# Two array tiles of 64 columns in place of four of 32 for a recurrent kernel's side matmuls and half of its state matmuls

## The chip, the cores and the metric

One core of a Trainium2 chip. The metric is device time in microseconds of the whole program, as the median of several runs; lower is better. The core's engines are TensorE (PE; its weight loads are listed apart as PEld), VectorE (DVE), ScalarE (ACT), GpSimd (POOL) and SyncE (SP, which issues the DMAs).

## The reference

Two layers, each added to its input. The first is an adapter layer whose low-rank weights (rank 8) are made per batch entry from a conditioning vector. The second is a gated recurrence over 256 time steps. Shapes: x is 32 x 256 x 256 (batch, time, features), all float32.

```python
# layer 0: a1, b1, a2, b2 (B, D, 8) come from the conditioning vector
u   = einsum('btd,bdr->btr', x, a2)
mid = gelu(x @ base_down + einsum('btr,blr->btl', u, b2))
v   = einsum('blr,btl->btr', b1, mid)
x   = x + x + mid @ base_up.T + einsum('bkr,btr->btk', a1, v)     # x + (x + out)

# layer 1: a recurrence, h starts as the conditioning vector
def step(h, z_t):
    gate  = sigmoid(h @ Wh.T + z_t @ Wz.T + b)
    h_new = tanh(h * (1 - alpha) + gate * z_t)
    return h_new
x = x + all h_new over time
```

## The kernel before

Features lie on partitions, in C = 2 chunks of 128; tokens lie along columns, time-major, batch inner. The 256 time steps are cut into NBLK = 16 blocks of TB = 16 steps, so a block has TOK = 512 token columns, and one step has B = 32 columns.

A step of the recurrence goes around four engines. `step` (TensorE, L356) multiplies the recurrent weights `wT` with the last state: `gate_h(0, 0)` and `gate_h(1, 0)` (L368, L369; output chunks 0 and 1, input chunk 0, called "h's first chunk" here) once the first half of the state is there, then `gate_h(0, 1)` and `gate_h(1, 1)` (L371, L372, "h's second chunk") once the second half is. They add into the banks `pre_gate`, where bias and z's part lie already. `gate_tanh` (ScalarE, L498) reads each output chunk, `scan` (VectorE, L603) combines gate, z and leaked state, `state_tanh` (ScalarE, L505) writes the new state `h_all`, and `leak_h` (VectorE, L594) prepares the next leak term.

Layer 0 of later blocks, and z's part of the gates of the next block, are TensorE's side work. `side_work(s, n)` (L299) is called behind `step(n, s)`, so the order on TensorE's queue is written out by hand: h's first chunk, h's second chunk, side work of step s, h's first chunk of the next step. In a full block side work is, by s: 0, two projections (`project_hid`, L230) and 256 columns of `up_base`; 1, 256 + 320 columns of `up_base`; 2, 192 + 384; 3, an adapter product (`up_adapter`, two products of 256) and 64; 4, 64 + 512; 5, an adapter product and 32 columns of `gate_z`; 6, two projections (`project_x`) and 256 columns of `gate_z`; 7, 224 + 352 columns of `gate_z`; 8, 9, 11 and 12, 512 columns of `down_base` and 32 of `gate_z`; 10, an adapter product and 32 of `gate_z`; 13, an adapter product; 14 and 15, 512 columns of `gate_z` each. Block 0 has four more products of 256 columns of `gate_z` (behind steps 0, 2, 5 and 6). Block 14 has no `project_x`, `down_base` or `down_adapter`, and `keep_busy` (256 columns) behind steps 8 to 13 instead; the last block has `keep_busy` behind each step and nothing else.

Each such product has 128 input rows and 128 output features. `in_tiles` (L238) issues it as NQ = 4 matmuls of 32 output features in four column tiles of the array; `whole` (L246) as a single one of 128. `whole` is used in the prologue only. `project` (L210) makes the rank-8 products: four matmuls of 32 output rows (4 batch entries x 8) over 64 columns for each input chunk, each with other weights and other columns, so each in a tile of its own. A float32 matmul shows in the profile as two passes, each with a weight load and a matmul: a call of `in_tiles` is 8 pairs of a load and a matmul, a full block's 31 side calls are 248 pairs, its four groups of projections 64, and its 16 steps of h 512.

VectorE's and ScalarE's own side work (masks, sums, outputs, gelus, biases) is issued between the parts of the recurrence. SyncE's queue loads x and stores the output of each block; its order is not touched.

Of the kernel before, what the change touches and what calls it, by code (L numbers as in the profile page):

```python
# [10 lines left out]
P = 128  # L11
# [6 lines left out]
def build(nc, x, cond, small, Wt, up, down_in, w1_in, W2, out):  # L18
# [13 lines left out]
    NQ = BG // QB  # L32
    assert C == 2 and G == 2 and NBLK >= 6

    with ExitStack() as ctx:
        def sb(name, shape, dt=F32):
            return ctx.enter_context(nc.sbuf_tensor(name, shape, dt))
# [50 lines left out]
        h_all = sb("h_all", [P, 2, C, TB, B])  # L88
# [117 lines left out]
        def _(pe):  # L206
# [28 lines left out]
                        pe.wait_ge(z_made, 4 * n)  # L235
                project(1, hid, g, v_made, bnk)

            def in_tiles(out_cols, weights, src, start=False, stop=False):  # L238

                for j in range(NQ):  # L240
                    rows = slice(j * P // NQ, (j + 1) * P // NQ)
                    mm = pe.matmul(out_cols[rows], weights[:, rows], src, start=start, stop=stop,  # L242
                                   skip_group_check=True, tile_position=(0, j * P // NQ))
                return mm

            def whole(out_cols, weights, src, start=False, stop=False):  # L246
# [12 lines left out]
            def up_base(n, m, k, t0=0, t1=TOK, how=in_tiles):  # L259

                if n > 0 and k == 0 and t0 == 0:

                    if m == 1:
                        pe.wait_ge(z_made, 4 * n)
                        pe.wait_ge(hid_made, 4 * (n + 1))
                    else:
                        pe.wait_ge(v_masked, 2 * (n + 1))
                return how(mlp[m][:, t0:t1], upT[:, k, m * P:(m + 1) * P], hid[:, k, t0:t1],
                           start=(k == 0 and t0 == 0))

            def adapter(rows, bank, src, m, groups, how=in_tiles):
                for g in groups:
                    mm = how(by_batch(bank[:, :])[:, :, g * BG:(g + 1) * BG], rows[:, g, m * P:(m + 1) * P],
                             src[:, g, :, :, :].rearrange("p s j b -> p s (j b)"), stop=(g == G - 1))
                return mm

            def down_adapter(n, m, banks=mlp, how=in_tiles):
                pe.wait_ge(u_masked, 2 * (n + 1))
                adapter(b2T, banks[m], u_sb, m, range(G), how).then_inc(mid_made, 1)
# [76 lines left out]
            def step(n, s):  # L356
                t = TB * n + s
                if t == 0:
                    return
                before, last = ((t - 1) // TB) % 2, (t - 1) % TB  # L360

                def gate_h(m, k, stop=False):

                    return in_tiles(pre_gate[n % 2][m][:, s * B:(s + 1) * B], wT[:, k, m * P:(m + 1) * P],
                                    h_all[:, before, k, last, :], stop=stop)

                pe.wait_ge(h_made, 2 * (t - 1) + 1)
                gate_h(0, 0)  # L368
                gate_h(1, 0)  # L369
                pe.wait_ge(h_made, 2 * t)  # L370
                gate_h(0, 1, stop=True).then_inc(gate_ready[0], 1)  # L371
                gate_h(1, 1, stop=True).then_inc(gate_ready[1], 1)  # L372
# [383 lines left out]
```

## Time and profile before

| | |
|---|---|
| median of 3 runs | 433.42 us (432.39 to 435.32) |
| the profiled execution | 432.01 us, its span 430.3 us |
| TensorE matmuls busy | 380.4 us (88%), 13,292 of them |
| TensorE weight loads busy | 221.0 us (51%), 13,292 of them |
| VectorE busy | 285.6 us (66%) |
| ScalarE busy | 208.1 us (48%) |
| granted TensorE clock | full over the whole span |
| DMA | 28.44 MB, of it 1.70 MB on the instruction queue |

The span is the time from the first to the last instruction. A matmul's end is modelled and matmuls overlap, so TensorE's busy share says little of how full it is. A row of the timeline merges like instructions that stand together: start, length of the stretch that they cover, their count, and in brackets the idle time of the engine ahead of it with what ended it. "issue" there is a wait for nothing that the profile shows.

### The profile page before, as it was taken

To read this page: it belongs to the slowest core of one execution; us is meant where nothing else is said; L and a number is where in the kernel's file an instruction comes from. 1 tells how busy PE (TensorE), PEld (TensorE's weight loads), DVE (VectorE), ACT (ScalarE), POOL (GpSimd) and SP (SyncE) were. 2 spreads that over 40 slices of the span, in tenths; PEclk is the share of its full clock that TensorE was granted. 3 is DMA by queue.
4 is the path that set the end of the run, shared out by engine and by line. 5 is a ranking of instruction groups with operands and counts; after the bars stand their busy time and mean duration, and the time that the engine had idled before them with its cause. 6 is when DMAs were issued, how large, how long until landed. Compare 5 with 4: busy or idle time off the path is not lost.

```text
span 430.3 us, 29242 instructions
## 1 busy us (share of the span) xinstructions
PE 380.4 (88%) x13292; PEld 221.0 (51%) x13292; DVE 285.6 (66%) x1239; ACT 208.1 (48%) x1160; POOL 3.0 (1%) x10
## 2 busy tenths in 40 slices
PE   5989999988999888998898999899889899998875
PEld 3436655544555644555465555555455455544332
DVE  2133676766777766777676777777667676767775
ACT  2022445454545545464454546454554545455453
POOL 2000000000000000000000000000000000000000
PEclk9999999999999999999999999999999999999999
DMA  7970121020202011020201102020201102000001
GB/s 282 424 305 6 49 65 40 6 78 27 78 30 78 29 35 46 29 78 29 77 30 34 69 10 78 29 78 29 77 30 38 57 16 79 29 29 29 29 29 52
DMA packets 13323, 28.44 MB, mean 66 GB/s; under 512 B 1264, under 2 KB 9616, under 8 KB 12176
## 3 DMA queue, kind: packets, MB, share of 16 engines
q1 hardware_dynamic: 13200, 26.58, 17.5%
q8 instruction: 104, 1.70, 1.7%
q14 instruction: 19, 0.16, 0.1%
HBM read 18.19 MB, written 8.39 MB: 62 GB/s over the span
## 4 chain that ended last, share of the span: by engine, by line
PE 81%; issue 9%; DMA 4%; ACT 2%; DVE 2%; SPq 1%; DVEq 0%
PE pre_gate L242 38%; PE mlp L242 37%; DMA w<-in_W 4%; PE mlp L215 4%; DVE pre L603 2%; PE mlp L248 1%; ACT h_all L505 1%; ACT pre L498 1%; SPq L151 1%; PE pre_gate L400 0%; PE pre_gate L248 0%; SPq L143 0%; DVE u_sb L569 0%; DVE adapt L664 0%; SPq L162 0%
## 5 line engine op out<-in xcount | busy, mean ns | idle before, releaser
L603 DVE TENSOR_TENSOR_SCAN pre<-zp,pre 128x64 f32<-128x64 f32 x512 | 123.0, 283 | 102.7 <-ACT pre L498 102.5
L242 PEld LDWEIGHTS pre_gate<-h_all,wT 128*32 128x32 f32 x8160 | 112.4, 110 | 110.4 <-ACT h_all L505 79.2
L242 PE MATMUL pre_gate<-h_all,wT 128*32 128x32 f32 x8160 | 142.0, 200 | 30.6 <-issue 22.6
L498 ACT ACTIVATE pre<-pre_gate 128x32 f32<-128x32 f32 x512 | 71.6, 182 | 124.8 <-PE pre_gate L242 116.9
L505 ACT ACTIVATE h_all<-pre 128x32 f32<-128x32 f32 x512 | 96.2, 197 | 64.9 <-DVE pre L603 64.9
L594 DVE SCALAR_TENSOR_TENSOR pre<-h_all,leak_col,zp 128x32 f32<-128x32 f32 x510 | 107.1, 254 | 8.7 <-ACT h_all L505 2.3
L242 PE MATMUL pre_gate<-zp,wT 128*32 128x32 f32 (+3 forms) x1384 | 94.8, 333 | 4.0 <-issue 3.9
L242 PE MATMUL mlp<-xT,down 128*32 128x512 f32 (+1 forms) x624 | 74.9, 535 | 0.7 <-issue 0.6
L242 PE MATMUL mlp<-hid,upT 128*32 128x256 f32 (+4 forms) x960 | 70.0, 381 | 2.1 <-issue 2.0
L242 PEld LDWEIGHTS pre_gate<-zp,wT 128*32 128x32 f32 x1384 | 44.5, 110 | 46.3 <-issue 39.6
L242 PE MATMUL mlp<-v_sb,a1T 128*32 128x256 f32 x512 | 36.3, 381 | 0.6 <-issue 0.5
L242 PEld LDWEIGHTS mlp<-hid,upT 128*32 128x32 f32 x960 | 26.8, 110 | 8.4 <-issue 4.1
L242 PE MATMUL mlp<-u_sb,b2T 128*32 128x256 f32 x448 | 30.3, 381 | 0.0
L577 DVE SCALAR_TENSOR_TENSOR zp<-xT,mlp 128x256 f32<-128x256 f32 x64 | 26.0, 409 | 5.7 <-PE mlp L242 5.7
L587 DVE TENSOR_TENSOR yT<-zp,h_all 128x256 f32<-128x256 f32 (+2 forms) x66 | 26.2, 399 | 0.2 <-ACT h_all L505 0.2
L491 ACT ACTIVATE pre_gate<-small_sb 128x256 f32<-128x256 f32 x60 | 22.9, 382 | 0.0
L487 ACT ACTIVATE hid<-mlp 128x256 f32<-128x256 f32 x60 | 22.5, 379 | 0.6 <-PE mlp L248 0.6
L242 PEld LDWEIGHTS mlp<-v_sb,a1T 128*32 128x32 f32 x512 | 15.4, 111 | 7.2 <-issue 2.4
L242 PEld LDWEIGHTS mlp<-xT,down 128*32 128x32 f32 x624 | 13.8, 111 | 2.6 <-issue 2.6
L242 PEld LDWEIGHTS mlp<-u_sb,b2T 128*32 128x32 f32 x448 | 12.7, 111 | 4.8 <-issue 0.5
L569 DVE TENSOR_TENSOR v_sb<-mlp,mask 128x256 f32<-128x256 f32 x30 | 12.4, 412 | 0.1
L215 PE MATMUL mlp<-xT,adapt 128*32 128x64 f32 x448 | 9.9, 222 | 1.9 <-issue 1.9
(66 smaller groups left out, 112.9 us busy)
## 6 DMA issues: line engine op xcount, KB each, us to landing
xT<-in_x SPq DMA_DIRECT2D x16, 512.0 KB, 4.7
w<-in_W SPq DMA_DIRECT2D x8, 1024.0 KB, 15.8
out<-yT SPq DMA_DIRECT2D x31, 256.0 KB, 2.8
wT<-in_Wt SPq DMA_DIRECT2D x1, 512.0 KB, 10.9
down<-in_down SPq DMA_DIRECT2D x1, 256.0 KB, 2.7
w<-in_w SPq DMA_DIRECT2D x1, 256.0 KB, 5.3
upT<-in_up SPq DMA_DIRECT2D x1, 256.0 KB, 15.0
out<-yT SPq DMA_DIRECT2D x1, 160.0 KB, 2.2
```

The costliest lines, as they stand in the source:

```text
L151: sp.dma_start(w2[:, i, k, :, :].rearrange("p g n -> p (g n)"), W2[QS[i], k]).then_inc(s_w2[i][k], 16)
L215: mm = pe.matmul(bnk[j * QB * R:(j + 1) * QB * R, c0 + g * TB * QB:c0 + (g + 1) * TB * QB] .rearrange("p (s b) -> p s b", s=TB), adapt[:, ...
L242: mm = pe.matmul(out_cols[rows], weights[:, rows], src, start=start, stop=stop, skip_group_check=True, tile_position=(0, j * P // NQ))
L487: act.activation(hid[:, m, half_of(half)], banks[m][:, half_of(half)], ACT.Gelu).then_inc(hid_made, 1)
L491: act.activation(pre_gate[n % 2][m][:, half_of(half)], cols[:, 4, m:m + 1].broadcast_to([P, HALF]), ACT.Copy).then_inc(bias_set, 1)
L498: act.activation(gl[c][:, :, 0], pre_gate[n % 2][c][:, s * B:(s + 1) * B], ACT.Tanh, scale=0.5).then_inc(gate_out, 1)
L505: act.activation(h_all[:, n % 2, c, s, :], pre[c][:, :, 1], ACT.Tanh, scale=0.5).then_inc(h_made, 1)
L569: dve.tensor_tensor(dst[:, g, :, :, :], bnk[:, c0 + g * TB * QB:c0 + (g + 1) * TB * QB] .rearrange("p (s o b) -> p s o b", s=TB, o=1).broa ...
L577: dve.scalar_tensor_tensor(zp[:, n % 2, m, half * SH:(half + 1) * SH, :, 1].rearrange("p s b -> p (s b)"), xT[:, n % 2, m, half_of(half)], ...
L587: dve.tensor_tensor(yT[:, c, s0 * B:s1 * B], zp[:, n % 2, c, s0:s1, :, 1].rearrange("p s b -> p (s b)"), h_all[:, n % 2, c, s0:s1, :].rear ...
L594: dve.scalar_tensor_tensor(gl[c][:, :, 1], state, leak_col[:, c:c + 1], zp[:, n % 2, c, s, :, 1], ALU.mult, ALU.add).then_inc(gate_ready[c ...
L603: dve.tensor_tensor_scan(pre[c].rearrange("p b j -> p (b j)"), zp[:, n % 2, c, s, :, :].rearrange("p b j -> p (b j)"), gl[c].rearrange("p ...
```

## The change

`in_tiles` takes the number of column tiles as an argument, and its default is now two tiles of 64 output features instead of four of 32. h's second chunk asks for four tiles, h's first chunk for two. `project` is as before (four tiles of 32), and so is `whole`. Every other caller of `in_tiles` (`up_base`, the adapter products, `gate_z`, `down_base` from block 2 on, `keep_busy`) takes the default. Columns, weights, sums, waits and the order of the calls stay.

```diff
-            def in_tiles(out_cols, weights, src, start=False, stop=False):
-
-                for j in range(NQ):
-                    rows = slice(j * P // NQ, (j + 1) * P // NQ)
+            def in_tiles(out_cols, weights, src, start=False, stop=False, tiles=2):
+
+                for j in range(tiles):
+                    rows = slice(j * P // tiles, (j + 1) * P // tiles)
                     mm = pe.matmul(out_cols[rows], weights[:, rows], src, start=start, stop=stop,
-                                   skip_group_check=True, tile_position=(0, j * P // NQ))
+                                   skip_group_check=True, tile_position=(0, j * P // tiles))
                 return mm
...
                     return in_tiles(pre_gate[n % 2][m][:, s * B:(s + 1) * B], wT[:, k, m * P:(m + 1) * P],
-                                    h_all[:, before, k, last, :], stop=stop)
+                                    h_all[:, before, k, last, :], stop=stop, tiles=2 if k == 0 else 4)
```

## Rows read from the trace of the kernel before

**Rows 1.** The page: span, busy time of TensorE, ScalarE's bias pieces.

```profile
span 430.3 us, 29242 instructions
...
PE 380.4 (88%) x13292; PEld 221.0 (51%) x13292; DVE 285.6 (66%) x1239; ACT 208.1 (48%) x1160; POOL 3.0 (1%) x10
...
L491 ACT ACTIVATE pre_gate<-small_sb 128x256 f32<-128x256 f32 x60 | 22.9, 382 | 0.0
```

**Rows 2.** Timeline, ScalarE: gate tanhs (start, length, engine, line, names, count, idle before).

```profile
42.23 0.18 ACT L498 ACTIVATE pre<-pre_gate 128x32 f32<-128x32 f32 x1 [3.03 <-PE pre_gate L242]
...
419.89 0.27 ACT L498 ACTIVATE pre<-pre_gate 128x32 f32<-128x32 f32 x2 [0.39 <-PE pre_gate L242]
...
426.42 0.28 ACT L498 ACTIVATE pre<-pre_gate 128x32 f32<-128x32 f32 x2 [0.39 <-PE pre_gate L242]
```

**Rows 3.** Timeline of one step, 205.0 to 205.7, several narrow windows.

```profile
205.04 0.20 ACT L505 ACTIVATE h_all<-pre 128x32 f32<-128x32 f32 x1
205.11 0.34 PE L242 MATMUL pre_gate<-h_all,wT 128*32 128x32 f32 x16
...
205.29 0.33 PE L242 MATMUL pre_gate<-h_all,wT 128*32 128x32 f32 x16
205.44 0.40 PE L242 MATMUL mlp<-u_sb,b2T 128*32 128x256 f32 x4
...
205.41 0.60 PEld L242 LDWEIGHTS mlp<-u_sb,b2T 128*32 128x32 f32 x16
205.44 1.05 PE L242 MATMUL mlp<-u_sb,b2T 128*32 128x256 f32 x16
205.62 0.28 ACT L498 ACTIVATE pre<-pre_gate 128x32 f32<-128x32 f32 x2 [0.39 <-PE pre_gate L242]
```

**Rows 4.** Waits, recurrence (first row), last block (others): us, times, longest.

```profile
PEld pre_gate L242 <- issue: 68.0, 166, 1.7
...
PEld pre_gate L242 <- ACT h_all L505: 12.7, 15, 0.8
ACT pre L498 <- PE pre_gate L242: 5.8, 15, 0.4
```

**Rows 5.** Timeline, weight loads behind a wait for "issue".

```profile
201.44 0.17 PEld L242 LDWEIGHTS pre_gate<-h_all,wT 128*32 128x32 f32 x9 [0.79 <-issue]
```

**Rows 6.** Instruction transfers and engines' busy time, 60 to 400 us.

```profile
q8 instruction: 90, 1.47, 1.8%
...
60.00:400.00 340.00, 306.38 (x11500) 180.74 (x11491) 241.01 (x1063) 176.51 (x1008) 0.00 (x0) 1.00 0.15 46
```

**Rows 7.** Timeline, prologue: last matmuls of one tile width, first loads of another.

```profile
14.56 1.02 PE L248 MATMUL pre_gate<-xT,down 128*128 128x512 f32 x2
...
15.51 0.12 PEld L400 LDWEIGHTS pre_gate<-w,hidT 128*32 128x32 f32 x3 [0.76 <-issue]
...
16.40 1.04 PE L400 MATMUL pre_gate<-w,hidT 128*32 128x512 f32 x8
17.37 0.30 PEld L248 LDWEIGHTS pre_gate<-xT,down 128*128 128x128 f32 x2 [0.84 <-issue]
...
37.91 0.59 PE L248 MATMUL pre_gate<-u_sb,b2T 128*128 128x256 f32 x2
...
38.43 0.18 PEld L242 LDWEIGHTS pre_gate<-small_sb,wT 128*32 128x32 f32 x10 [0.33 <-issue]
```

**Rows 8.** Timeline, one pass of a whole-width matmul over 512 columns.

```profile
11.52 0.59 PE L248 MATMUL mlp<-xT,down 128*128 128x512 f32 x1
```

**Rows 9.** Timeline, passes of 32 columns: four tiles, then whole width, narrow windows.

```profile
203.81 0.25 PE L242 MATMUL pre_gate<-h_all,wT 128*32 128x32 f32 x5
...
203.81 0.28 PE L242 MATMUL pre_gate<-h_all,wT 128*32 128x32 f32 x9
...
11.95 0.30 PE L392 MATMUL pre<-cT,w 128*128 128x32 f32 x2
...
11.95 0.42 PE L392 MATMUL pre<-cT,w 128*128 128x32 f32 x3
```

## The prediction

> **What bounds the kernel now.** I read the page first. Its busy shares [rows 1] make TensorE look like the bound, but a matmul's end is modelled and its neighbours overlap it, so that share decides nothing. The recurrence does. The timeline of the last block [rows 2] shows ScalarE's pair of gate tanhs start at 419.89 and, five steps later, at 426.42: a step of 1.306 us (6.53 over 5). One such step in detail [rows 3]: h's first chunk begins at 205.11, behind the first state tanh; the second at 205.29, 0.05 behind the second state tanh (205.04 + 0.20); the gate tanhs at 205.62; then scans, state tanhs and the next step's first chunk. From the second chunk's start to the next first chunk's start is 1.306 - 0.18 = 1.13 us, and side work must fit in there.
>
> The whole recurrence does not run at that pace. The first gate tanh is at 42.23, those of the last step at 426.42 [rows 2]: 384.2 us for 255 steps, where 255 x 1.306 is 333.1. So 51.1 us are excess; some 1.7 of them are block 0's four extra half-width gate matmul groups (4 x 0.43). What is the rest? The table of waits has TensorE waiting for "issue", for nothing the profile shows, in stretches up to 1.7 us, and in the last block not once: that table's two longest rows there are the chain's own waits, 15 of each [rows 4]. An example [rows 5]: nine loads of h's last matmuls come 0.79 us late, at 201.44. The table of transfers explains it: between 60 and 400 us, 90 instruction transfers of 16 KB for 11,500 matmuls, each with a weight load: 128 pairs per transfer, one each 3.78 us [rows 6]. At the 1.306 pace a block of 16 steps, 824 pairs by the code, would want one each 20.9 x 128/824 = 3.25 us. The last block wants 40 pairs a step, so one each 4.2 us, and has no such waits. I read the excess as TensorE starved of instructions.
>
> **What the change removes.** A call of in_tiles issues 4 instead of 8 pairs. Per block: h's 512 pairs become 384, the 31 side calls' 248 become 124, projections keep 64. 824 becomes 572, and at any step above 1.31 us a transfer is wanted each 4.7 us or later. That covers the 3.78, so I take the fetch waits as gone: -49.4 us. Bounds: nothing gone (0) to all.
>
> **Streaming costs nothing either way.** A pass of 256 columns takes 0.217 us for four tiles (four passes 1.05, one 0.40 [rows 3]); one of 512 columns takes twice that, 0.43, for a single whole-width matmul (two passes 1.02, one 0.59 [rows 7, 8]). So two tiles stream as fast as either. Small passes are different, since loads set their pace. h's groups of four 32-column matmuls follow each other by 0.03 us (0.25, then 0.28 with the next four [rows 9]); whole-width loads of 128 columns pace theirs by 0.12 (0.30, then 0.42 with one more [rows 9]). The trace has no 64-column load: its pace lies between 0.03 and 0.12. Four times the columns add 0.08 to 0.09, so a column costs 0.8 to 0.9 ns, and I take 0.03 + 32 x 0.85 = 0.058.
>
> **What it adds: changes of tile width.** The trace has no change between 64 and 32 columns, only between 32 and whole width, in the prologue [rows 7]. There the first load of the new width never runs ahead. It comes 0.07 us before the modelled end of the last matmul of the old: 17.37 against 16.40 + 1.04; 15.51 against 14.56 + 1.02; 38.43 against 37.91 + 0.59. So from 32 to whole and back, behind 256 and 512 columns. Within one width the next loads run far ahead (205.41, where that chunk's modelled end is 205.62 [rows 3]). In array time: the last of the two passes begins at 37.91 + 0.217, its last column goes in at 38.34, and the load follows at 38.43, a gap of 0.09 us; plus a load no longer hidden (at 0.85 ns a column 0.027 for 32 columns, about 0.053 for 64). Bounds for 64 against 32: no gap at all, or this one. I take this one, the nearest row.
>
> The Trainium skill ("TensorEngine Tiling (Array Packing)", Key Properties) states that changing the tiling mode, and not just the tile, drains TensorE, and lists 128x64 and 128x32 as separate configurations. By that rule the sum below holds; were it only for whole width, the first rival's would.
>
> **The new step where the chain decides.** The first chunk, from its first load: the modelled end was at +0.34 [rows 3]. Four groups at 0.058 and a longer first load, less two tile offsets, make it about +0.43. The second chunk is in another width, so its load starts at +0.36, where it now starts at +0.18 by the state tanh. From there all is as before: 1.13 + 0.356 = 1.483 us.
>
> **The new step where TensorE decides.** From the second chunk's first load: its modelled end +0.33 [rows 3], next width's load +0.26, loaded +0.31; side work S; then the first chunk in the same width, without a gap, its last matmul 0.18 behind side's end, modelled end +0.20, less 0.07. Together 0.62 + S. S by the code, in passes (512 columns 0.43, others by columns, 32 or 64 columns 0.058, a projection's pass 0.056): 0.86 after s = 13, 14, 15; 0.88 after s = 0 and 6 (projections stay in four tiles, so the one change comes later in the step); 0.97 to 0.98 after the other eleven. That side work just fitted the old 1.13 - 0.15. Now it is 3 x 1.483 + 2 x 1.50 + 11 x 1.593 = 24.97 us a full block, against 24.3 before ((384.2 - 19.6)/15).
>
> **Sum.** 14 full blocks 349.6; block 14 24.4 (steps 0 to 5 and 7 as before, 1.50 + 6 x 1.593, the other nine on the chain); last block 15 x 1.483 = 22.2; block 0's extras 1.7: 397.9 us against 384.2, so +13.7. Or by parts: -49.4 of fetch waits, +63.1 of longer steps. The prologue ends in two-tile work with 32-column passes, eight groups at 0.058 against 0.03: +0.2. The end behind the last gate tanh (3.8 us) is untouched. DVE's and ScalarE's side pieces lie inside longer steps and cost nothing; if that cover went they would show as ScalarE queueing, 0.38 us a piece [rows 1]. The profiled execution took 432.0 us, its span 430.3 [rows 1]; so 432.0 + 13.9 = 445.9, call it 446. The median of the runs, 433.4, lies 1.4 above that execution; by the starvation reading that is fetch time varying, which the new kernel has none of, so I don't add it. 446 is 2.9% above the median.
>
> **Rivals.** (a) No drain between 64 and 32 columns: other side. The first chunk's last group begins at +0.053 + 3 x 0.058, and the second chunk's first column goes in one load (0.027 + 0.005) later, at about +0.257, where it now does at 0.18 + 0.027. That makes 1.306 + 0.05 = 1.36 us on the chain; TensorE's own sum loses two gaps and two bare loads, 0.62 - 0.26 + S, 1.34 at most, so all steps take 1.36. 255 x 1.36 + 1.7 = 348.5, less 384.2: -35.7, and 396 us. For it: no row has this pair of widths. Against: three changes of the other pair behave alike, in both directions. The full sum crosses no change where the gap is 0.06 us instead of 0.09 (13.7 us over 15 blocks, 0.91 us, by 27 gaps a block that lie on the path: two in each of eleven steps, one in each of five). (b) A drain of half the size between neighbours: second chunk's load at +0.31, 1.44 on the chain, 0.53 + S for TensorE: about 23.7 a block and 426 us. (c) The fetch waits do not go, because instructions come late for another reason than their number: with half of them left 446 + 25 = 471. Against: the last block, with 40 pairs a step, has none. (d) The change doing nothing measurable needs gain and cost to cancel within 1%, 429 to 438 us.
>
> **Numbers.** Full drain 0.70, with its own range of 438 to 455 (0.03 us a step, the unseen 64-column load, is 8 us); (a) 0.15 at 396; (b) 0.10 at 426; (c) 0.05. Leaving out (a) and (c), the range is 415 to 458. About 1% is what a measurement of this kernel can tell from no change. Faster by over 1%: (a), most of (b) and a sliver of the forecast, 0.25. Within 1%: 0.09. Slower: 0.66.
>
> **What would show it.** Right: gate tanhs of the last block 1.48 us apart; "issue" waits of 0.5 us and more gone; the first chunk's end 0.07 behind the second chunk's first load, even with the second state tanh long over; side work's first load 0.26 behind the second chunk's; TensorE instruction transfers down by some 30%, from 104 to about 73. Wrong: second-chunk loads still 0.18 or at most 0.24 behind the first's, which is rival (a), and the forecast falls with that one term.

## The result, and the profile after

| | before | after |
|---|---|---|
| median | 434.37 us (432.39 to 439.89, 4 runs) | 448.82 us (448.65 to 449.64, 4 runs) |
| span of the profiled execution | 430.3 us | 446.9 us |
| TensorE pairs of load and matmul | 13,292 | 9,272 |
| instruction transfers of 16 KB | 104 | 72 |

The changed kernel takes 1.0352 times as long as the kernel before (95% interval 1.0305 to 1.0399). The forecast was 446 us, 2.9% above the median of 433.4 that it started from. Note the spread too: 7.5 us between the runs of before, 1.0 us between those of after.

The page of the changed kernel, against [rows 1]:

```profile
span 446.9 us, 21202 instructions
...
PE 433.4 (97%) x9272; PEld 278.0 (62%) x9272; DVE 284.0 (64%) x1239; ACT 208.0 (47%) x1160; POOL 3.0 (1%) x10
...
q8 instruction: 72, 1.18, 1.1%
```

The recurrence's two ends and its pace in the last block, ScalarE's timeline, against [rows 2]:

```profile
42.57 0.18 ACT L498 ACTIVATE pre<-pre_gate 128x32 f32<-128x32 f32 x1 [3.22 <-PE pre_gate L242]
...
437.09 0.27 ACT L498 ACTIVATE pre<-pre_gate 128x32 f32<-128x32 f32 x2 [0.56 <-PE pre_gate L242]
...
443.02 0.28 ACT L498 ACTIVATE pre<-pre_gate 128x32 f32<-128x32 f32 x2 [0.56 <-PE pre_gate L242]
```

Four steps take 5.93 us, so one takes 1.483 where it took 1.306. ScalarE waits 0.56 us for TensorE's gates in each, and waited 0.39. The recurrence from first to last gate tanh takes 400.5 us (384.2 before).

One step of a full block, the one behind which an adapter product stands alone (s = 13 of block 9), several narrow windows, against [rows 3]:

```profile
291.03 0.22 PEld L242 LDWEIGHTS pre_gate<-h_all,wT 128*32 128x32 f32 x16
291.29 0.14 PEld L242 LDWEIGHTS mlp<-u_sb,b2T 128*64 128x64 f32 x2
...
291.91 0.38 ACT L505 ACTIVATE h_all<-pre 128x32 f32<-128x32 f32 x2 [0.27 <-DVE pre L603]
292.16 0.31 PEld L242 LDWEIGHTS pre_gate<-h_all,wT 128*64 128x64 f32 x8 [0.24 <-ACT h_all L505]
292.21 0.38 PE L242 MATMUL pre_gate<-h_all,wT 128*64 128x32 f32 x8
...
292.51 0.19 PEld L242 LDWEIGHTS pre_gate<-h_all,wT 128*32 128x32 f32 x12
...
292.78 0.67 PE L242 MATMUL pre_gate<-zp,wT 128*64 128x512 f32 x2
292.78 0.20 PEld L242 LDWEIGHTS pre_gate<-zp,wT 128*64 128x64 f32 x4
```

h's second chunk (32 columns wide) loads at 291.03, the side work's first load of 64 columns follows at 291.29: +0.26, as worked out. The next first chunk loads at 292.16, +1.13. Both state tanhs are over at 291.91 + 0.38 = 292.29, yet the second chunk loads only at 292.51, which is 0.355 behind the first chunk's load and 0.08 before that chunk's modelled end (292.21 + 0.38). Nothing but the width holds it: the drain of [rows 7] holds between 64 and 32 columns too. The Trainium skill's statement in "TensorEngine Tiling (Array Packing)", Key Properties, that a change of tiling mode drains TensorE, agrees with this 0.355.

The table of waits (engine, line, what it waited for: us, times, longest), against [rows 4], and the instruction transfers and engines between 60 and 400 us, against [rows 6]:

```profile
ACT pre L498 <- PE pre_gate L242: 141.1, 257, 3.2
...
PEld pre_gate L242 <- issue: 32.7, 115, 0.3
```

```profile
q8 instruction: 61, 1.00, 1.2%
...
60.00:400.00 340.00, 340.00 (x7754) 223.95 (x7750) 231.96 (x1030) 171.11 (x978) 0.00 (x0) 1.00 0.14 44
```

No wait for "issue" in the recurrence's line is longer than 0.3 us; before, the longest was 1.7. What is left of them are gaps between loads while a long matmul streams. 61 transfers in 340 us, one each 5.6 us, are well below what the fetch can do. So one limit went and another came.

### The profile page after: what moved, and what is told of

It is laid out like the page before. It is cut to its first block, busy times and chain, and to the rows that moved or that the text cites. A ratio compares the mean times of both kernels' runs of the same rounds, so it can differ in the third digit from the quotient of the medians.

```text
span 446.9 us, 21202 instructions
## 1 busy us (share of the span) xinstructions
PE 433.4 (97%) x9272; PEld 278.0 (62%) x9272; DVE 284.0 (64%) x1239; ACT 208.0 (47%) x1160; POOL 3.0 (1%) x10
## 4 chain that ended last, share of the span: by engine, by line
PE 89%; DMA 4%; ACT 2%; DVE 2%; SPq 1%; issue 1%; DVEq 0%
PE pre_gate L242 44%; PE mlp L242 40%; DMA w<-in_W 4%; PE mlp L215 3%; DVE pre L603 2%; PE mlp L248 1%; ACT h_all L505 1%; ACT pre L498 1%; SPq L151 1%; PE pre_gate L400 0%; PE pre_gate L248 0%; SPq L143 0%; DVE u_sb L569 0%; DVE adapt L664 0%; SPq L162 0%
## 5 line engine op out<-in xcount | busy, mean ns | idle before, releaser
L242 PEld LDWEIGHTS pre_gate<-h_all,wT 128*64 128x64 f32 x6120 | 143.9, 119 | 77.2 <-ACT h_all L505 64.2
L242 PE MATMUL pre_gate<-h_all,wT 128*64 128x32 f32 x6120 | 165.9, 207 | 4.1 <-ACT h_all L505 3.6
L242 PE MATMUL pre_gate<-zp,wT 128*64 128x32 f32 (+2 forms) x692 | 90.2, 347 | 0.0
L242 PE MATMUL mlp<-xT,down 128*64 128x512 f32 (+1 forms) x312 | 74.7, 557 | 0.0
L242 PEld LDWEIGHTS pre_gate<-zp,wT 128*64 128x64 f32 x692 | 43.5, 136 | 42.9 <-issue 32.3
L242 PE MATMUL mlp<-hid,upT 128*64 128x256 f32 (+3 forms) x480 | 67.7, 392 | 0.0
L242 PE MATMUL mlp<-v_sb,a1T 128*64 128x256 f32 x256 | 34.4, 391 | 0.0
L242 PEld LDWEIGHTS mlp<-hid,upT 128*64 128x64 f32 x480 | 26.5, 136 | 8.1
L242 PE MATMUL mlp<-u_sb,b2T 128*64 128x256 f32 x224 | 30.4, 392 | 0.0
L491 ACT ACTIVATE pre_gate<-small_sb 128x256 f32<-128x256 f32 x60 | 22.9, 381 | 0.0
L242 PEld LDWEIGHTS mlp<-v_sb,a1T 128*64 128x64 f32 x256 | 15.6, 136 | 6.0
```

Of the source, the lines that this page charges most:

```text
L491: act.activation(pre_gate[n % 2][m][:, half_of(half)], cols[:, 4, m:m + 1].broadcast_to([P, HALF]), ACT.Copy).then_inc(bias_set, 1)
```

## The experiments

### The instruction fetch without the width: half of the pairs, one width

Against the kernel before; the slices and tile positions stay those of four tiles:

```diff
-            def in_tiles(out_cols, weights, src, start=False, stop=False):
+            def in_tiles(out_cols, weights, src, start=False, stop=False, tiles=2):
...
-                for j in range(NQ):
+                for j in range(tiles):
...
-                                    h_all[:, before, k, last, :], stop=stop)
+                                    h_all[:, before, k, last, :], stop=stop, tiles=2 if k == 0 else 4)
```

> The kernel before, all in column tiles of 32, but the side products and h's first chunk issue only two of their four tiles, so half of their output features are left out. TensorE issues as many load and matmul pairs a block as the changed kernel (572 in place of 824), streams as long as before, and never changes the tile width. If the kernel before loses its 49.4 us above 1.306 us a step to late instructions, all of it goes: steps of 1.306 us, 333.1 + 1.7 for block 0's extras + 42.2 + 3.8 at the ends + 1.7 around the span = about 383 us, no wait for issue of 0.5 us in the recurrence. Rival, the excess is something else (ScalarE's or VectorE's side pieces, DMA traffic): those are all still there, so about 433 us.

Measured: 383.78 us, 0.8793 times before (0.8717 to 0.8869). Gate tanhs inside a full block, and its waits:

```profile
200.46 0.27 ACT L498 ACTIVATE pre<-pre_gate 128x32 f32<-128x32 f32 x2 [0.39 <-PE pre_gate L242]
...
203.07 0.27 ACT L498 ACTIVATE pre<-pre_gate 128x32 f32<-128x32 f32 x2 [0.39 <-PE pre_gate L242]
...
214.82 0.27 ACT L498 ACTIVATE pre<-pre_gate 128x32 f32<-128x32 f32 x2
```

```profile
PEld pre_gate L242 <- issue: 36.3, 116, 0.5
```

Eleven steps take 14.36 us, 1.305 each, under all of VectorE's and ScalarE's side pieces and all DMA traffic, and no weight load of the recurrence waits longer than 0.5 us for "issue". The excess was the number of TensorE's instructions. Against the profiled execution of before (432.0), from which the forecast started, it is worth 48.2 us; against the median of before in the runs beside it (438.2) it is 54.4, since that kernel's time varies. From here to the changed kernel, with the same number of pairs, it is +65.0 us: wider loads, and changes of width.

The trace of the kernel before shows the transfers at work, too. In its recurrence 48 weight loads wait for "issue" for over 0.5 us, 41 us in all. From one of them to the next there are 127 or 128 loads, or a multiple of that, as many as one transfer brings; and each of these waits ends 1.2 to 1.6 us after an instruction transfer has ended.

### The reverse: more pairs where none were missing

Against the kernel before:

```diff
-                in_tiles(mlp[1][:, 0:HALF], down[:, 0, 0:P], xT[:, 0, 0, 0:HALF], start=True, stop=True)
+                for i in range(parts):
+                    c = slice(i * HALF // parts, (i + 1) * HALF // parts)
+                    in_tiles(mlp[1][:, c], down[:, 0, 0:P], xT[:, 0, 0, c], start=True, stop=True)
...
-                    keep_busy()
+                    keep_busy(8 if n == LAST else 1)
```

> The kernel before; only the last block's filler product is issued as 8 calls over 32 columns in place of one over 256: 96 pairs of a load and a matmul a step in place of 40, the same columns, TensorE's own time about 0.51 us in place of 0.43, well inside the 0.98 us that the chain leaves. If instructions come at one transfer of 128 pairs each 3.78 us at best, a step of the last block takes 0.75 x 3.78 = 2.8 us in place of 1.306, the program 23 us more: about 457 us. Rival, the number of instructions does not matter as long as TensorE's own time fits: last block unchanged at 1.306, about 434 us.

Measured: 459.65 us, 1.0433 times before (1.0315 to 1.0551). The last block's gate tanhs (start, length, idle before), then transfers and engines from 414 to 454 us (granted clock third from the end), then the page's clock by slices:

```profile
414.94 0.27 ACT L500 ACTIVATE pre<-pre_gate 128x32 f32<-128x32 f32 x2 [0.39 <-PE pre_gate L242]
416.33 0.27 ACT L500 ACTIVATE pre<-pre_gate 128x32 f32<-128x32 f32 x2 [0.47 <-PE pre_gate L242]
419.88 0.29 ACT L500 ACTIVATE pre<-pre_gate 128x32 f32<-128x32 f32 x2 [2.63 <-PE pre_gate L242]
...
454.72 0.29 ACT L500 ACTIVATE pre<-pre_gate 128x32 f32<-128x32 f32 x2 [0.49 <-PE pre_gate L242]
```

```profile
q8 instruction: 11, 0.18, 1.9%
...
414.00:454.00 40.00, 22.21 (x1448) 20.08 (x1440) 14.91 (x68) 10.09 (x61) 0.00 (x0) 0.57 0.06 18
```

```profile
PEclk9999999999999999999999999999999999997555
```

Fifteen steps take 39.8 us in place of 19.6, 2.65 each (2.8 expected), with the same columns streamed. The first of them, of 1.39 us, is hardly starved. From the second on, every 128th load waits 1.5 to 2.2 us for "issue", eleven times; the first and the last of these waits, in the timeline of the weight loads:

```profile
419.48 0.31 PEld L242 LDWEIGHTS pre_gate<-h_all,wT 128*32 128x32 f32 x16 [2.13 <-issue]
...
456.65 0.50 PEld L242 LDWEIGHTS mlp<-xT,down 128*32 128x32 f32 x29 [1.82 <-issue]
```

The ends of the two are 37.17 us apart, with 1,280 loads between them: 3.72 us for 128 pairs. That is the fetch at its limit, close to the 3.78 of the forecast; 0.75 x 3.72 is 2.79.

The granted clock was 1.00 from 412 to 419 us, 0.54 from 419 to 424 and 0.50, the lower of TensorE's two levels, from there on: it fell at the end of the first of these waits. At the lower level a step without a fetch wait takes 1.41 us (453.31 to 454.72), and h's 32 matmuls cover 0.65 us in it, where they cover 0.51 in the last block of before. So about 0.1 us of such a step is the clock's. The 1.39 us from 414.94 to 416.33 are not: the clock was at its upper level there, and a load came 0.42 us late, at 415.73.

### Where the width changes cost: three splits of the change

Each diff is against the changed kernel. Side work in two tiles, both chunks of h in four:

```diff
-                                    h_all[:, before, k, last, :], stop=stop, tiles=2 if k == 0 else 4)
+                                    h_all[:, before, k, last, :], stop=stop, tiles=4)
```

> Only the side products in two tiles of 64, both chunks of h in four of 32. The changes of width stand around the side work; none is left between the chunks. With a gap of 0.09 us and a bare load at each change: chain 1.306 us where side work is short, TensorE 0.55 + S elsewhere (S is side work's stream): 1.42 after s = 13 to 15, 1.43 after 0 and 6, 1.53 after the other eleven, about 23.9 us a block, last block back at 1.306 us a step, 700 pairs a block so no late instructions: about 427 us, faster than before and than the changed kernel. If the changed kernel's loss came from the wider tiles being slow in themselves and not from the changes around them, this would be near 445.

Only h's first chunk in two tiles:

```diff
-            def in_tiles(out_cols, weights, src, start=False, stop=False, tiles=2):
+            def in_tiles(out_cols, weights, src, start=False, stop=False, tiles=4):
```

> Only h's first chunk in two tiles of 64; side work in four of 32 as before. Changes of width on both sides of the first chunk. Chain 1.483 us a step as in the changed kernel; TensorE 0.60 + S: 1.575 for the eleven full steps, 1.483 for the rest: 24.8 us a block, 696 pairs so no late instructions, last block 1.483 a step: about 443 us. So nearly the whole loss would come with the first chunk alone. If the side work's wider tiles made the loss, this would be near 433.

All but the projections in two tiles:

```diff
-                                    h_all[:, before, k, last, :], stop=stop, tiles=2 if k == 0 else 4)
+                                    h_all[:, before, k, last, :], stop=stop, tiles=2)
```

> h's second chunk in two tiles too: only the projections keep four. No change of width between the chunks or around side work, except around projections (two changes behind s = 0 and 6). Chain: the chunks' eight groups at 0.058 us, the gate some 0.095 us later than before, 1.40 us a step; TensorE 0.46 + S, 1.44 for the eleven full steps, 1.61 for the two with projections: about 23.3 us a block, last block 1.40 a step: about 420 us. If the changes of width were harmless and the 64-column loads the cost, this would be slower than the changed kernel, above 449, since more loads are wide.

| | median, us | against before | step, last block | s = 13 | s = 9 | s = 0 |
|---|---|---|---|---|---|---|
| side only | 426.99 | 0.9797 (0.9735 to 0.986) | 1.306 | 1.40 | 1.49 | 1.46 |
| first chunk only | 446.25 | 1.0231 (1.0161 to 1.0301) | 1.483 | 1.48 | 1.54 | 1.50 |
| all two | 419.79 | 0.9621 (0.9569 to 0.9673) | 1.381 | 1.38 | 1.44 | 1.60 |
| the change | 448.82 | 1.0352 (1.0305 to 1.0399) | 1.483 | 1.48 | 1.59 | 1.50 |

Steps are medians from gate tanh to gate tanh, us. The last block of the three in ScalarE's timeline: side only, first chunk only, all two, each with two rows six steps apart.

```profile
413.31 0.27 ACT L498 ACTIVATE pre<-pre_gate 128x32 f32<-128x32 f32 x2 [0.39 <-PE pre_gate L242]
...
421.15 0.27 ACT L498 ACTIVATE pre<-pre_gate 128x32 f32<-128x32 f32 x2 [0.39 <-PE pre_gate L242]
```

```profile
428.89 0.27 ACT L498 ACTIVATE pre<-pre_gate 128x32 f32<-128x32 f32 x2 [0.57 <-PE pre_gate L242]
...
437.79 0.27 ACT L498 ACTIVATE pre<-pre_gate 128x32 f32<-128x32 f32 x2 [0.56 <-PE pre_gate L242]
```

```profile
405.99 0.30 ACT L498 ACTIVATE pre<-pre_gate 128x32 f32<-128x32 f32 x2 [0.46 <-PE pre_gate L242]
...
414.27 0.30 ACT L498 ACTIVATE pre<-pre_gate 128x32 f32<-128x32 f32 x2 [0.47 <-PE pre_gate L242]
```

The pattern settles it. A width change between h's two chunks stands on the chain at any load of side work: +0.177 us a step (1.483 against 1.306), with the side work in wide tiles (the change) or in narrow ones (first chunk only). Width changes around the side work alone are invisible where there is slack (1.306 in the last block) and cost 0.10 us (behind s = 13) to 0.2 us (behind s = 1 to 4) where there is none. And making *more* of TensorE's work wide, all two, is 29 us faster than the change, since it removes the change of width between the chunks. 64-column loads do cost something: 0.075 us a step of the last block there, the gate's later end. Late instructions explain nothing of the order of these four: all have 700 pairs a block or fewer, and the longest wait of a weight load for "issue" in the recurrence is 0.4 us in side only and 0.3 in the other three.

First chunk only came out 3 us over its forecast of 443, side only and all two on theirs (427 and 420). For side only that is in part luck: behind s = 9 a step took 1.49 us where 1.53 was expected, behind s = 0 it took 1.46 where 1.43 was.

### The term that was mis-sized: columns of zp

Against the changed kernel, in `gate_z`:

```diff
-                                zp[:, n % 2, k, t0 // B:t1 // B, :, 1].rearrange("p s b -> p (s b)"), stop=stop)
+                                wT[:, :, :].rearrange("p c n -> p (c n)")[:, t0:t1], stop=stop)
```

> The changed kernel, but the gate products of side work stream columns that stand side by side in SBUF (weights, so the gate values are not the right ones) in place of zp's every second element. My working took 0.43 us for 512 columns whatever their source; behind steps 7, 14 and 15 the changed kernel took 0.05, 0.035 and 0.035 us more than that. If the stride of the source is the reason, these steps take 1.588, 1.483 and 1.483 us, and the program 2 us less, about 447. If it is something about gate products (their bank, their waits), they stay at 1.636, 1.517 and 1.519.

Measured: 446.86 us, 2.0 below the changed kernel. Behind steps 7, 14 and 15: 1.587, 1.483 and 1.483 us (medians), where the changed kernel has 1.636, 1.518 and 1.518. The table of lines, by form (count, busy, mean ns): the changed kernel first, then this one.

```profile
L242 PE MATMUL mlp<-xT,down 128*64 128x512 f32 x224 | 60.4, 618 | 0.0
L242 PE MATMUL pre_gate<-zp,wT 128*64 128x512 f32 x120 | 33.7, 638 | 0.0
```

```profile
L242 PE MATMUL pre_gate<-wT 128*64 128x512 f32 x120 | 32.4, 618 | 0.0
```

A matmul over 512 of zp's columns, which take every second element, has a mean of 638 ns; over contiguous ones 618, like `down_base`'s. Bank, waits and place are the same, so it is the source. Two things differ in it, the step of two elements and the buffer, which VectorE works on as well. Which of them costs the time was not separated. The stride is the likelier one: the first pass of such a call was modelled at 662 to 666 ns in all steps and the second at 610 to 613, whatever VectorE did meanwhile.

### Fewer instructions by fewer calls

Against the kernel before; the first line stood behind step 3, the pieces taken away otherwise behind 4, 5, 6 and 8 to 12:

```diff
-                    up_base(n + 1, 0, 0, 12 * U, 14 * U)
...
-                    up_base(n + 1, 0, 0, 14 * U, TOK)
+                    up_base(n + 1, 0, 0, 12 * U, TOK)
...
-                    gate_z(n + 1, 0, 1, 0, U)
...
-                    gate_z(n + 1, 0, 1, U, 9 * U)
+                    gate_z(n + 1, 0, 1, 0, 9 * U)
...
-                if mid and s in (8, 9, 10, 11, 12):
-                    gate_z(n + 1, 1, 1, (s + 3) * U, (s + 4) * U)
+                if mid and s == 8:
+                    gate_z(n + 1, 1, 1, 11 * U, TOK)
```

> The kernel before, all in tiles of 32, with the same columns in fewer calls: the five 32-column gate pieces behind steps 8 to 12 in one of 160 behind step 8, the 32-column piece of step 5 joined to that of step 6, the 64-column piece of step 3 to that of step 4. 776 pairs a block in place of 824. Steps 4 and 8 become too full for the chain by 0.10 and 0.15 us. If late instructions bound the kernel, a block takes 776/128 x 3.78 = 22.9 us in place of 24.3: about 20 us less, 414 us. If they do not, the two fuller steps cost 0.25 us a block, 4 us more.

The same, with the adapter products in two tiles:

```diff
-            def adapter(rows, bank, src, m, groups, how=in_tiles):
+            def adapter(rows, bank, src, m, groups, how=in_two):
...
-            def down_adapter(n, m, banks=mlp, how=in_tiles):
+            def down_adapter(n, m, banks=mlp, how=in_two):
```

> The merged kernel, and the adapter products alone (behind steps 3, 5, 10, 13) in two tiles of 64: 744 pairs a block. Each of those four steps pays two changes of width (1.40 us in place of 1.306, as measured behind step 13 with only the side work in two tiles). Chain and lateness 20.9 + 0.25 + 4 x 0.10 = 21.6 us a block, instructions 744/128 x 3.78 = 22.0: about 22.0, 34 us less than before: about 400 us. If changes of width were the only thing that mattered, it would be 1 to 2 us slower than the merged kernel.

Measured: merged 422.91 us, 0.9594 times before (0.9522 to 0.9666); with the adapters in two tiles 414.35 us, 0.9422 (0.9326 to 0.9518), the fastest complete kernel of the study. The direction held for both, the size only in part: 414 and 400 were expected. Some of the distance is the start of the sum: the kernel before had a median of 441.6 us in the runs beside them, so they took 18.7 and 27.3 us off where 20 and 34 were expected. The rest is in the blocks: the 14 full blocks of the merged kernel take 23.8 us each on average, not 22.9. The average over a block was the wrong ruler. In the merged kernel, steps 0 to 8 have 480 of a block's 776 pairs, steps 9 to 15 have 296. At 3.72 us for 128 the first want 13.9 us and the others 8.6, where the chain's pace gives 11.75 and 9.14. They take 14.29 and 9.54 us on average over the 14 full blocks, 0.1 us of the first for block 0's extra gate products. Its waits:

```profile
PEld pre_gate L242 <- issue: 35.0, 78, 2.3
PE pre_gate L242 <- issue: 14.8, 18, 2.2
```

Waits of up to 2.3 us are still there. I read it so: the crowded half of a block is still starved, while the other half wants fewer transfers than could come, and what it could spare doesn't carry over. The rest, 14.29 less 13.9 and 9.54 less 9.14, I have not traced.

The same six calls fewer a block where nothing is starved:

> The kernel with everything but the projections in two tiles of 64, and the same calls merged as in the merged kernel (six calls a block fewer). The merging took 4% where TensorE lacked instructions. Here it has enough, so only TensorE's own time counts: steps 3, 5, 9 to 12 get emptier and fall to the chain's 1.38 us (0.06 us each), steps 4, 6 and 8 fuller by 0.10, 0.03 and 0.15: about 0.1 us a block, 1 to 2 us in all, about 418 us. If fewer calls were a gain in themselves, as in the merged kernel, it would be near 402.

Measured: 420.77 us, 0.9654 times before (0.9635 to 0.9674), against 419.79 unmerged: no gain. The merging that gave 4% to the starved kernel gives nothing to this one; the 1 to 2 us that were expected did not come either. Steps 3 and 9 to 12 did fall to 1.38 us, but step 5 did not (1.46, 1.45 unmerged), and step 6 grew by 0.07 in place of 0.03.

## Why the prediction was right

The forecast, 446 us and slower, held: 448.8, inside its own range of 438 to 455. Point by point:

- **The excess is TensorE starved of instructions, -49.4 us.** Shown by taking the pairs away in one width (-48.2 us), by adding pairs in the last block (+20 us there), and by waits that stand one transfer's 128 loads or a multiple apart. The change brought 72 transfers where some 73 were foreseen. That the starved time varies and the rest doesn't fits the spreads of the runs: 7.5 us before, 1.0 after.
- **The chain's step, 1.483 us.** Measured 1.483 in the last block: load of the second chunk at +0.355 (0.356), side work's at +0.26.
- **TensorE's step, 0.62 + S.** 1.59 to 1.60 behind s = 8 to 12 (0.62 + 0.97 to 0.98), 1.50 behind s = 0 (0.62 + 0.88), 1.48 behind 13. The group pace of 0.058 us for a 64-column load, for which no row existed, holds: in the step shown above, the first chunk's eight matmuls end 0.43 behind their first load (292.16 to 292.59), as worked out.
- **A step that missed: "A pass of 512 columns takes 0.43 us", for all sources alike.** Gate products read every second element, and take more: behind s = 7, 14 and 15 the steps were 1.636, 1.518 and 1.518 in place of 1.588, 1.483 and 1.483. A full block took 25.1 us, not 24.97, 1.8 us over 14 blocks. Its contiguous twin gave 2.0 us back. The table of before had it already: its mean for such a matmul is 617 ns against 596 for `down_base`'s, a row that I did not use.
- **Block 0.** It took 27.46 us, some 0.65 more than the others with the 1.7 for its extra gate products. Only about 0.1 of that is the columns of zp: the contiguous twin's block 0 still takes 27.21. The recurrence's first step alone takes 2.50 us (2.45 in the twin). Why its surplus is larger than worked out stays open.
- **The prologue**, +0.2 foreseen, +0.34 measured (first gate tanh 42.57 against 42.23). That settles nothing: two other kernels with the prologue of before have it at 42.45 and 42.48.
- **The sum**: 446.9 us of span against 444.2 in the working (446 less the 1.7 around the span). Those terms are nearly all of the difference.
- **Rivals.** No drain (a) is out: 0.355, not at most 0.24. Half a drain (b) is out by the same number. Fetch waits that stay (c) are out: the longest is 0.3 us. Gain and cost that cancel within 1% (d) are out too, at 3.5%.

The forecast's fetch interval of 3.78 us was an average over 340 us, where the starved last block of the kernel with more pairs gave 3.72. It did no harm here, since the change went far below that limit (a transfer is wanted each 5.6 us). What misjudged the two kernels that came near it was to compare the average pairs of a whole block with it.

## What to carry to other kernels

Count TensorE's instructions as a resource: where its loads and matmuls are short, divide the pairs of each stretch (not of the whole) by what one transfer brings, and compare with the interval between transfers. Tiles of another width save instructions, but each change of width between neighbours costs a drain and a bare load; put none on a chain, and if a width must differ, let it differ around work that has slack. Two tiles for all but the projections took 4% off; the same with h's second chunk left at four tiles added 3.5%.

## What was not expected of the hardware

- In the last block of the kernel with more pairs, the granted clock fell to its lower level behind a wait for instructions of 2.1 us, and was 0.57 on average over 414 to 454 us: waiting for instructions made the instructions slower too (1.41 in place of 1.306 us for steps without a wait). Such a wait alone does not do it: the merged kernel has one of 2.3 us, and its clock stayed full through the recurrence.
- A starved kernel's time wanders: before had medians of 434.4, 438.2, 441.6 and 436.0 us beside the four groups of runs. The groups ran on different chips, so part of that can be the chip's; but within one group it spread over 8.7 us (437.2 to 445.9). All in two tiles, in its four runs, stayed within 0.7 us.
- A matmul over 512 of zp's columns, every second float32 element, takes 638 ns in place of 618, 3% of its modelled length and some 5% of its streaming time (0.451 us a pass in place of 0.43, from a pass's start to that of the next matmuls).
